# Second pass of a two-layer graph and state-space kernel: order of work on GpSimd, ScalarE, VectorE and TensorE changed

### What is the reference?

```
x = x + gcn(layernorm(x), adj)                      # first product
h = layernorm(x)
z, xBC, dt = split(h @ W_in)
xh, B, C = split(silu(conv4(xBC)));  dt = softplus(dt + dt_bias)
cum = cumsum(dt * A) in each chunk
Y  = (C B^T * exp(cum_l - cum_s)) (xh * dt)         # inside a chunk
Y += C state * exp(cum);  state = state * exp(cum_end) + B^T (exp(cum_end - cum) * xh * dt)
Y  = (Y + xh * D) * silu(z)
Y  = Y * rsqrt(mean(Y*Y) + eps) * norm_w
x  = x + (Y @ W_out) @ W_lin + b_lin
x  = x + gin(layernorm(x), adj);  x = x + moe(layernorm(x))
```

### What does the change do?

- GpSimd: the power for the root mean square (`rms`) is issued for chunk `step - 3` and no longer for `step - 2`, so the loop has one step more; the bias add (`x1b`) moves behind `next_rstd`.
- ScalarE: the second copy of C on the upper 64 partitions (`cs_twice`) is no longer a third Silu of the convolution's output but a Copy of `cs`, and stands in chunk step 0 between the two exponentials, with a semaphore of its own; the carry of the convolution moves from ahead of the chunk steps to the end of step 2.
- TensorE and VectorE: the state sums (matmuls to `b3`) come behind y's matmuls, and the state update behind y's.
- The sums of squares go to column `D` of the projection's bank (`tr_ps` or `b2`) and no longer to a column of `b4`; four waits for `rv` and one for `xT` go with that.

```diff
 def chunk_scores(a, c):
-    wait(pe, p1["act"], 5 * a + 5)
+    wait(pe, p1["act"], 4 * a + 4)
     wait(pe, p1["xT"], n)
     if c == 0:
         wait(pe, p1["xbc"], 3 * a + 3)
-        wait(pe, p1["rv"], C * a)
...
 def chunk_outputs(a, c):
-    wait(pe, p1["xdd"], n + 1)
+    wait(pe, p1["y"], 2 * n)
     wait(pe, p1["st"], 2 * n)
-    (two state sums into b3; st_ps)
-    wait(pe, p1["y"], 2 * n)
     wait(pe, p1["m"], n + 1)
     wait(pe, p1["xdt"], n + 1)
     (y's eight matmuls into b6; y_ps)
+    wait(pe, p1["xdd"], n + 1)
+    (two state sums into b3; st_ps)
...
 def chunk_squares(b, a, c):
     wait(pe, p1["ssq"], n + 1)
-    wait(pe, p1["xT"], C * b)
-    wait(pe, p1["rv"], n)
+    bk = (tr_ps, b2)[c % 2]
     for k in range(2):
-        ins = mm(b4[:, DI + 2 * DS + c:DI + 2 * DS + c + 1], y[i][:, k * P:(k + 1) * P], pc("ones", 0, 1),
+        ins = mm(bk[:, D:D + 1], y[i][:, k * P:(k + 1) * P], pc("ones", 0, 1),
...
 # TensorE, ahead of the projections
     wait(pe, p1["xT"], C * a)
-    wait(pe, p1["rv"], C * a)
     mm(b4[:], pc("w_in", DI + 2 * P, DI + 3 * P), xhat_t[:]).then_inc(p1["proj_ps"], 1)
...
 # ScalarE, ahead of the chunk steps
     A(cs[:], conv[2][DS:2 * DS, 1, :], ACT.Silu, bias=cb[DS:2 * DS, :]).then_inc(p1["act"], 1)
-    A(cs_twice[DS:2 * DS], conv[2][DS:2 * DS, 1, :], ACT.Silu, bias=cb[DS:2 * DS, :]).then_inc(p1["act"], 1)
...
     A(dece[:, 0], dec[:], ACT.Exp).then_inc(p1["dece"], 1)
-    A(xbc[:, :, 0:TAPS - 1], xbc[:, :, BT:BT + TAPS - 1], ACT.Copy).then_inc(p1["carry"], 1)
 # ScalarE, in the chunk steps
     A(decay[i][:].rearrange("p h l -> p (h l)"), b5[:], ACT.Exp).then_inc(p1["ee"], 1)
+    if c == 0:
+        wait(act, p1["act"], 4 * a + 2)
+        wait(act, p1["cx"], C * a)
+        A(cs_twice[DS:2 * DS], cs, ACT.Copy).then_inc(p1["c_twice"], 1)
     wait(act, p1["ec_ps"], n + 1)
     A(grown[i][:].rearrange("p k l -> p (k l)"), b7[:, 0:DI], ACT.Exp).then_inc(p1["ec"], 1)
...
+    if step == 2:
+        A(xbc[:, :, 0:TAPS - 1], xbc[:, :, BT:BT + TAPS - 1], ACT.Copy).then_inc(p1["carry"], 1)
...
 # VectorE, in the chunk steps
     wait(dve, p1["ec"], n + 1)
-    wait(dve, p1["act"], 5 * a + 3)
+    wait(dve, p1["c_twice"], b)
...
     if 1 <= step <= C:
+        wait(dve, p1["y_ps"], n + 1)
+        wait(dve, p1["ss_ps"], n - 1)
+        (two updates of y)
         wait(dve, p1["dece"], 3 * a + 2)
         wait(dve, p1["st"], 2 * n)
         wait(dve, p1["y_ps"], n)
         wait(dve, p1["st_ps"], n + 1)
         (two updates of the state)
-        wait(dve, p1["y_ps"], n + 1)
-        wait(dve, p1["ss_ps"], n - 1)
-        (two updates of y)
     if 3 <= step < C + 3:
-        V.tensor_scalar(msq[:, c:c + 1], b4[:, DI + 2 * DS + c:DI + 2 * DS + c + 1], 1.0 / DI, RMS_EPS,
+        V.tensor_scalar(msq[:, c:c + 1], (tr_ps, b2)[c % 2][:, D:D + 1], 1.0 / DI, RMS_EPS,
                         ALU.mult, ALU.add).then_inc(p1["rv"], 1)
...
 # GpSimd
     tb = ts(a, C)
+    if not isinstance(b, int) or b > 1:
+        next_rstd(a - 1)
     wait(pool, ln_norm, 4 * (NB + a + 1))
     hold(Q)
     Q.tensor_tensor(x[:, tb, :], x[:, tb, :], pc("b_lin").unsqueeze(1).broadcast_to([P, C, D]), ALU.add).then_inc(p1["x1b"], 1)
-    if not isinstance(b, int) or b > 1:
-        next_rstd(a - 1)
-    for step in range(C + 2):
+    for step in range(C + 3):
...
-        if step >= 2:
-            c, n = step - 2, C * a + step - 2
+        if step >= 3:
+            c, n = step - 3, C * a + step - 3
             wait(pool, p1["rv"], n + 1)
             wait(pool, p1["x2"], C * a)
             Q.tensor_tensor(rms[:, c:c + 1], msq[:, c:c + 1], neg_half[:, 0:1], ALU.pow).then_inc(p1["rms"], 1)
-        if isinstance(b, int) and b == NB and step >= C:
-            tile_rstd(step - C)
+        if isinstance(b, int) and b == NB and step > C:
+            tile_rstd(step - C - 1)
```

More of the change, by code:

```diff
@@ L244, in build @@
         names1 = ("z_sb zt_ps x1 xt_ps xt_sb dtraw_ps proj_ps zp_ps xbc dt_in dt_soft dt da cums_ps zs conv carry act cols "
-                  "end_ps rowT_ps dec dece xT_ps xT rb_ps ee ec_ps ec cx gt_ps m rest mid rows xdt xdd y_ps y y2 ssq ss_ps rv rms o_ps "
+                  "end_ps rowT_ps dec dece xT_ps xT rb_ps ee ec_ps ec cx c_twice gt_ps m rest mid rows xdt xdd y_ps y y2 ssq ss_ps rv rms o_ps "
                   "x2 x1b st_ps st fhi flo xh_hi xh_lo").split()
@@ L618, in chunk_outputs @@
                 ins.then_inc(p1["y_ps"], 1)
+                wait(pe, p1["xdd"], n + 1)
+                added = xdd[i][:].rearrange("p (k e d) -> p e k d", k=2, e=2)
+                for e in range(2):
+                    ins = mm(b3[DS * e:DS * (e + 1), 0:2 * HD].rearrange("p (k d) -> p k d", k=2), xt[i][:, DI:DI + DS], added[:, e],
+                             tile_position=(0, DS * e))
+                ins.then_inc(p1["st_ps"], 1)
             def chunk_project(b, a, c):
@@ L1473, in taps @@
                         if i == 1:
-                            wait(dve, p1["act"], 5 * a)
+                            wait(dve, p1["act"], 4 * a)
                         V.scalar_tensor_tensor(out=conv[k][:, i % 2, :], in0=src, scalar=w, in1=conv[k][:, (i - 1) % 2, :],
@@ L1520, in iter1 @@
                         c, n, i = step - 1, C * a + step - 1, (step - 1) % 2
+                        wait(dve, p1["y_ps"], n + 1)
+                        wait(dve, p1["ss_ps"], n - 1)
+                        for k in range(2):
+                            t = slice(k * P, (k + 1) * P)
+                            V.scalar_tensor_tensor(out=y[i][:, t], in0=xs[k][:, c * P:(c + 1) * P], scalar=pc("skip", k, k + 1),
+                                                   in1=b6[:, t], op0=ALU.mult, op1=ALU.add).then_inc(p1["y"], 1)
                         wait(dve, p1["dece"], 3 * a + 2)
```

### What does the profiler show before the change?

The page is one execution under the profiler, slowest core; times in us unless marked ns, Lnnn a source line. Parts: engine busy times, 40 slices in busy tenths (PEclk is TensorE's granted clock), DMA queues, the critical chain, the costliest instruction groups (busy, mean ns, idle before and its releaser), DMA issues.

```text
span 1039.1 us, 20342 instructions
## 1 busy us (share of the span) xinstructions
PE 965.1 (93%) x6134; PEld 513.5 (49%) x6134; DVE 722.0 (69%) x1746; ACT 606.5 (58%) x917; POOL 277.3 (27%) x299
## 2 busy tenths in 40 slices
PE   4989999999888999989899999989999999999997
PEld 1334444444343645555555545554555555555464
DVE  4888889887466596969687775665655746657366
ACT  4676677776436464738384654433764836638266
POOL 0432544533211424343434333150001010010100
PEclk9999999999899999999999999999999999999998
DMA  9999999999799495959586684827466474674500
GB/s 368 415 417 418 418 419 419 409 400 404 273 364 371 168 329 198 351 198 346 199 297 246 239 300 145 315 71 261 152 227 203 172 259 158 208 225 168 172 1 21
DMA packets 75562, 278.56 MB, mean 268 GB/s; under 512 B 8448, under 2 KB 8448, under 8 KB 75136
## 3 DMA queue, kind: packets, MB, share of 16 engines
q1 hardware_dynamic: 74304, 270.57, 70.6%
q10 hardware_dynamic: 576, 5.38, 1.3%
q0 software_dynamic: 640, 2.10, 0.5%
HBM read 208.80 MB, written 69.21 MB: 268 GB/s over the span
## 4 chain that ended last, share of the span: by engine, by line
PE 49%; issue 16%; ACT 14%; DVE 9%; DMA 6%; POOL 5%; SPq 0%; DVEq 0%; ACTq 0%; POOLq 0%
PE acc_ps L398 30%; PE b_ps L398 18%; DMA ring<-adj_dram 6%; ACT wide L1125 3%; ACT union L1123 3%; DVE x L1645 2%; POOL y L1815 2%; DVE halves L335 2%; ACT union L1134 1%; POOL union L1801 1%; ACT wide L1136 1%; ACT wide L1051 1%; POOL rms L1822 1%; ACT L1058 1%; ACT L1039 1%
## 5 line engine op out<-in xcount | busy, mean ns | idle before, releaser
L335 DVE TENSOR_TENSOR halves<-ring,halves 128x1024 f16<-128x1024 f32 x128 | 157.9, 1255 | 41.8 <-ACT halves L327 41.3
L398 PE MATMUL acc_ps<-ring,feat 128*128 128x512 f16 x768 | 183.2, 382 | 3.0 <-DVE feat L1423 2.1
L327 ACT ACTIVATE halves<-ring 128x1024 f16<-128x1024 f32 x128 | 131.5, 1052 | 55.5 <-DMA ring<-adj_dram 34.3
L398 PEld LDWEIGHTS acc_ps<-ring,feat 128*128 128x128 f16 x768 | 73.6, 99 | 87.9 <-issue 15.3
L398 PE MATMUL acc_ps<-halves,feat 128*128 128x512 f16 x384 | 92.2, 391 | 16.6 <-DVE halves L335 15.6
L398 PE MATMUL acc_ps<-halves,sup 128*128 128x512 f16 x384 | 95.9, 395 | 10.2 <-DVE halves L335 10.0
L261 POOL TENSOR_TENSOR spare<-neg_half 128x1 f32<-128x1 f32 x40 | 67.2, 1680 | 135.5 <-DVE deg L1290 81.0
L335 DVE TENSOR_TENSOR union<-ring,union 128x1024 f16<-128x1024 f32 x64 | 79.2, 1251 | 15.3 <-ACT union L327 15.2
L398 PE MATMUL acc_ps<-union,feat 128*128 128x512 f16 x384 | 88.3, 379 | 0.8 <-DVE union L335 0.8
L398 PE MATMUL acc_ps<-ring,sup 128*128 128x512 f16 x384 | 89.0, 379 | 0.0
L1710 POOL TENSOR_TENSOR rstd<-var,neg_half 128x4 f32<-128x4 f32 x24 | 31.8, 1327 | 189.8 <-DVE var L1180 189.8
(11 more groups left out here) (230 smaller groups left out, 1727.4 us busy)
## 6 DMA issues: line engine op xcount, KB each, us to landing
ring<-adj_dram SPq DMA_DIRECT2D x192, 512.0 KB, 9.4
ring<-saved_halves SPq DMA_DIRECT2D x192, 512.0 KB, 4.9
saved_halves<-halves SPq DMA_DIRECT2D x96, 512.0 KB, 7.0
saved_halves<-union SPq DMA_DIRECT2D x32, 512.0 KB, 9.6
side<-x_dram SPq DMA_DIRECT2D x4, 512.0 KB, 6.5
out_dram<-x POOLq DMA_DIRECT2D x8, 256.0 KB, 3.8
x<-x_dram ACTq DMA_DIRECT2D x1, 1792.0 KB, 15.4
par<-par_dram ACTq DMA_DIRECT2D x1, 1666.5 KB, 10.1
```

The lines of the kernel that those rows point to most:

```text
L327: nc.scalar.activation(buffer(ph, q)[:, 0], ring[:, q % SLOTS], ACT.Copy).then_inc(hi_done, 1)
L335: dve.tensor_tensor(buffer(ph, q)[:, 1], ring[:, q % SLOTS], buffer(ph, q)[:, 0], ALU.subtract).then_inc(lo_done, 1)
L398: return nc.tensor.matmul(o, l, r, start=start, stop=stop, **k)
```

### How fast was the old version?

| what | before |
|---|---|
| median of 3 runs | 1038.97 us (1038.91 to 1046.06) |
| profiled execution, its own time | 1040.84 us |
| its span | 1039.1 us |
| granted TensorE clock, mean | 0.986 |
| busy TensorE | 965.1 us (93%) |
| busy VectorE | 722.0 us (69%) |
| busy ScalarE | 606.5 us (58%) |
| busy GpSimd | 277.3 us (27%) |
| steady block of the second pass, 464.70 to 512.50 | 47.80 us, of which TensorE is busy 44.45, VectorE 37.31, ScalarE 27.85, GpSimd 18.81 |

### Did it help?

The kernel now needs 1.3% less time.

The changed kernel takes 1028.15 us (median of 6 runs, 1025.66 to 1032.48), the kernel before 1040.7 us beside it (median of 6, 1037.43 to 1047.31). The ratio is 0.9872, with a 95% interval of 0.983 to 0.9915: 12.5 us less by the medians, 9 to 18 by the interval. The profiled execution took 1030.66 us; its span is 1028.2 us, against 1039.1.

The account below looks back on a forecast made before the run. TensorE was taken to bound the second pass, so only shortening its waits counts: 10.4 + 1.8 + 1 = 13.2 us, less 0.7 for growing waits, gives 1039.0 - 12.5 = 1026.5 us, range 1021 to 1033.

Parts of the forecast that it names:

- The main cause: GpSimd's queue, second pass: with the power a step later, TensorE's 10.4 us wait for the second multiply goes entirely.
- The two small terms: Second pass: new columns for the sums of squares save 1.8 us; ScalarE's shorter chain ahead of the exponential about 1.
- State sums behind y, the carry and the bias lie in slack: 0: Moved state sums, convolution's carry and GpSimd's bias add: claimed to lie in slack and change the time by 0.
- The sum: Whole kernel: 10.4 + 1.8 + 1 = 13.2 us saved, about 1.65 a block, before 0.7 taken off.
- waits that grow behind: Allowance of 0.7 us taken off the 13.2 us gain for other waits growing.
- The strongest way to the other side: Block's end: late powers, sums and residual adds hold VectorE, low halves over 1.7 us later per block, about 1040 us.
- the low halves: TensorE's wait of 6.6 us over eight blocks, in a chain starting from its last squares; claimed to stay.

### Why the prediction came out right, and the step in it that failed

**The main cause: right.** The prediction said that GpSimd's power, waiting for a sum of squares, held the two products behind it in the queue, and that TensorE lost 1.3 us a block on them. In the changed kernel that wait, 10.4 us over the second pass, is gone. The prediction gave the two products 1.4 us; in the changed kernel those for the last chunk take 2.5 us (490.48 to 493.01), and TensorE still does not wait for them. The kernel before with nothing but the powers a step later took 1024.62 us, 15.4 less than before, and its steady block 46.55 us for 47.85.

**The two small terms: right.** The prediction took 1.8 us off for the sums of squares in another bank and about 1 of 2.1 for the shorter chain on ScalarE. The first wait went altogether, the second fell from 2.1 to 0.4 us, more than was foreseen. With both of GpSimd's moves undone, these parts and the state sums behind y took 0.65 us off a block. The prediction had set the state sums at 0; in that kernel the wait for GpSimd's products fell from 10.4 to 8.9 us and its releaser was the first product, which points to the state sums, but with the powers late that gain is part of the 10.4. Neither they nor the convolution's carry were tested alone.

**"State sums behind y, the carry and the bias lie in slack: 0": wrong for the bias.** This step failed. It looked only at who waits for the bias add's result, and nobody does soon. But in its new place the add (1.26 us) runs beside VectorE's third product of the convolution, which takes 1.39 us in place of 0.49. That product stands in VectorE's queue ahead of `da` (the product of dt and A), for which TensorE waits 0.6 us in seven blocks. With only the bias add put back a block took 46.00 us in place of 46.87, and the kernel 20.5 us less than before in place of 12.5; moved alone it made the kernel 9.7 us slower. Cut to 4 elements a partition in the new place, it cost nothing (45.98 us). The old place had the same collision, with a VectorE subtraction that took 1.55 us for 0.69, but there the delay did not lengthen the block. The Trainium skill, "SBUF — State Buffer", section "SBUF: two separate sides", has it that GpSimd and a VectorE instruction in a two-port mode or with two SBUF inputs take a shared port pair exclusively, and that the one that starts later blocks until the other is done. The traces agree in direction and order: the product started 0.15 us after the add and ended 0.28 us after it. They do not show that it stood still for the whole time, as 0.28 us is less than the 0.49 that it takes alone, nor in which mode it ran.

**The sum: right in total, by errors of opposite sign.** That the total came within 2 us of the 1026.5 predicted, and the difference at the 12.5 forecast, is luck. 0.7 us had been set aside for waits that grow behind; by blocks it was 7 x 0.87 = 6.1 us. At full clock a block gives 47.85 - 46.00 = 1.85 us without the bias's move, so 14.8 over eight blocks where the prediction added up 13.2. The first block, where that move changes nothing, should give these 1.85 and the other seven 0.98 each: 8.7 us. The medians differ by 12.5. Much of the gap, as far as the runs show, is TensorE's clock, which the prediction did not count:

| kernel | median clock, its own and that of before beside it | clock difference x 1040 us | full-clock blocks | sum | measured |
|---|---|---|---|---|---|
| powers alone late | 0.9875, 0.984 | -3.6 | 8 x -1.30 = -10.4 | -14.0 | -15.4 |
| all but GpSimd's moves | 0.9885, 0.984 | -4.7 | 8 x -0.65 = -5.2 | -9.9 | -9.0 |
| all but the bias's move | 0.989, 0.984 | -5.2 | 8 x -1.85 = -14.8 | -20.0 | -20.5 |
| all, the bias add cut short | 0.990, 0.985 | -5.2 | 8 x -1.87 = -15.0 | -20.2 | -22.3 |
| bias's move alone | 0.981, 0.984 | +3.1 | 7 x +0.76 = +5.3 | +8.4 | +9.7 |

The third column is an estimate that takes the kernel to be bound by TensorE throughout. The sum comes within 2.1 us in all five, and the intervals of the measured differences are 3 to 4 us to either side. The blocks alone lie outside the interval in the first four and at its edge in the last, so something beside them counts, and the clock has about the right size. It is not shown why the clock differs: the kernel with GpSimd's moves undone keeps 8.9 of the 10.4 us of waiting and has 0.9885 all the same.

For the changed kernel (median clock 0.9885) only one clock of the kernel before was recorded beside it, 0.986. The two traces account for their own difference of 10.9 us: 8.7 as above by full-clock blocks; plus 2.6 in the last two blocks, where the kernel before had a clock of 0.97 and the changed one 1.00; minus 2.0 in the first block, where the clock was 0.94 before and 0.91 in the changed kernel; and plus 1.5 ahead of the second pass, where nothing was changed (the pass's first `z_t` copy starts at 305.27 before and 303.74 after). The 1.6 us from there to the 12.5 of the medians are not explained.

**The strongest way to the other side: did not come.** The prediction feared that powers and residual adds, a step later, would bunch at the block's end and delay the low halves. That wait stayed at 6.6 us over the pass.

### What carries over to other kernels?

On an engine that serves several others in order, put the instruction with the latest input behind those whose results another engine needs soonest: here that gave 1.3 us a block, with nothing computed differently. Before moving a GpSimd instruction "into slack", look in the timeline at which VectorE instruction it will run beside and who waits for that one, as well as who waits for its own result. Test each part of a bundled change alone; one part here gave back 0.87 us of each block's 1.85.

### What did the runs show of the hardware that was not expected?

**A VectorE instruction that started during a GpSimd one was stretched by a little less than what was left of that one.** The product of 128 x 512 in fp32 took 1.39 us beside a GpSimd add of 1.26 us of which 1.11 were left, 0.90 more than alone, and 0.48 beside an add of 0.20 us. The subtraction took 0.86 us more than its 0.69 beside the same add with 1.00 left.

**Short waits of TensorE come ahead of a lower clock.** With the bias add alone moved, three of the five blocks in the middle of the pass took 50.1 to 50.3 us and the other two 48.6. These are stretches of the second of the three, of 50.25 us (us, then busy us and instructions of PE, PEld, DVE, ACT, POOL, the granted clock, the share of DMA and GB/s).

```profile
498.40:500.40 2.00, 0.71 (x6) 0.52 (x4) 0.22 (x2) 0.00 (x0) 1.62 (x3) 1.00 0.00 0
500.40:502.40 2.00, 1.74 (x21) 1.19 (x22) 0.66 (x3) 0.42 (x1) 0.81 (x2) 0.89 0.00 0
502.40:504.40 2.00, 2.00 (x6) 0.80 (x5) 1.34 (x5) 0.04 (x1) 1.36 (x2) 0.50 0.00 0
504.40:506.40 2.00, 2.00 (x13) 1.60 (x12) 0.43 (x2) 0.38 (x1) 0.19 (x1) 0.76 0.00 0
506.40:508.40 2.00, 2.00 (x11) 0.99 (x10) 0.03 (x1) 0.00 (x0) 0.36 (x1) 1.00 0.00 0
```

TensorE is busy for 0.71 of 2 us, while it waits for GpSimd's multiply, and then the granted clock falls to 0.50, the lower level of 1.2 GHz, and goes back to 1.00, that is 2.4 GHz. The block loses 1.6 us. The same wait is in every block of that kernel and of the kernel before, where the second to the sixth block stay at 1.00, so it is not enough by itself. The profiled executions of the four kernels without that wait show no fall in these five blocks, but the one with the powers alone late has a clock of 0.97 in its last block. The Trainium skill's "Trainium Architecture — The Big Picture", section "What this means for kernel authors", says that TensorE runs at 1.2 or 2.4 GHz depending on recent activity. The trace agrees: 0.50 and 1.00 of full speed, with the fall behind the stretch of 0.71 us.

**In the first block of the pass the clock falls in every trace, and not always at the same place.** These are three stretches of the changed kernel, and then two of the kernel with the bias add put back.

```profile
331.70:335.70 4.00, 1.75 (x15) 1.01 (x14) 1.27 (x2) 3.87 (x8) 0.00 (x0) 0.94 0.91 286
335.70:339.70 4.00, 4.00 (x11) 1.77 (x11) 2.34 (x3) 2.68 (x5) 1.23 (x2) 0.50 0.79 317
339.70:343.70 4.00, 4.00 (x25) 2.52 (x26) 1.02 (x2) 2.25 (x4) 1.23 (x2) 0.50 0.80 278
```

```profile
307.80:311.80 4.00, 1.84 (x8) 0.96 (x9) 2.95 (x13) 0.63 (x1) 1.86 (x1) 0.90 0.86 243
311.80:315.80 4.00, 2.02 (x7) 0.80 (x6) 2.39 (x2) 2.54 (x4) 1.42 (x2) 0.50 1.03 407
```

In both the fall begins within four us of which TensorE was busy for less than half. At the lower clock it is busy all through in the changed kernel; in the other it is busy for half the time, and the DMA engines are full. The first block, in which the bias's move changes nothing, took 56.94 us in the one and 51.52 in the other. No run tells how much of these 5.4 us the place of the fall makes.
